# Two graph layers on eight cores: the five filling products behind TensorE's first eight are taken out

## The chip, the cores and the metric

The kernel runs on all 8 NeuronCores of one Trainium2 chip (two dies of four cores). The cores do not talk to each other. The metric is the device time of the slowest core, in microseconds (us). The time before is the median of three runs, 78.22 us.

## What is computed

The input is `x` and `adj`, 64 graphs of 128 nodes with 128 features each and a 128 x 128 adjacency. Two layers are applied, each to a layer norm with ReLU, and each is added to what went in:

```python
h = maximum(layernorm(x), 0)
agg = epsilon * h + adj @ h                    # layer 0
u = agg @ W1 + b1                              # 128 -> 512
u = silu(u * rsqrt(mean(u * u) + eps) * rms_weight)
x = x + u @ W2 + b2                            # 512 -> 128
h = maximum(layernorm(x), 0)
c = relu(bn1(conv1(h)))                        # layer 1: 1 tap, then 17 taps along the nodes
x_conv = relu(bn2(conv2(c)) + h)
s = h @ w_se.T + b_se
A = exp(-dist2(s, s)) * adj
x_nmp = A @ relu(h @ w_msg.T + b_msg)
x = x + gru_gates([x_conv, x_nmp], h)          # r, z, n
```

## The kernel before

Each core has 8 graphs, worked on as four pairs of graphs (`a` = 0 to 3; a pair is 256 columns), and later as two groups of four graphs (`g` = 0, 1). Every engine has one stream of instructions in an order that is written out by hand; semaphores say when an operand is there. All inputs are fetched at the start by SyncE, in the order x0, adj0, w1t, x1, adj1, w1, x2, adj2, x3, adj3, w2 and then layer 1's weights; the small vectors (`vec`, which hold epsilon and b1 among others) are fetched by ScalarE's queue.

TensorE's stream begins with `keep_warm(WARM)`, eight products of 512 columns of zeros with a matrix of ones, which start as soon as VectorE has written those two tiles and whose result nobody reads. Behind them, for pair 0:

- `bias_squares()` sums b1 squared over its 512 values, with four columns; it needs `vec`.
- `aggregate(0)` is adj times h for the two graphs of pair 0. It waits for `adj_eps` (GpSimd adds epsilon on the diagonal; that needs `vec` and adj0) and for `h1` (layer norm: VectorE, GpSimd, ScalarE, from x0).
- `gram_matrix()` makes W1 times its transpose from `w1t` in four products (the program has f32 products as two instructions each). ScalarE copies the result into `gram`.
- `quadratic(0)` multiplies `gram` with `agg`, which ScalarE has copied meanwhile. VectorE then forms `quad`.
- `mean_square(0)` sums `quad` over the features. From that the inverse root mean square of the hidden layer is known before the hidden layer itself is there.
- Then come `w1(0, 0)`, `aggregate(1)`, `w1(0, 1)`, `rms_rows(0)`, `quadratic(1)` and so on, the pairs interleaved.

`keep_warm` takes a number of products and a place in PSUM to write to, by default bank 7. The three further calls write to bank 5, which is used for messages much later. From `conv1` on the products of layer 1 are made in three parts each (high and low halves, lines 329, 330 and 333).

Of the kernel before, what the change touches and what calls it, by code (L numbers as in the profile page):

```python
# [78 lines left out]
def build(nc, lots, vectors, out):  # L79
    with ExitStack() as ctx:  # L80
# [82 lines left out]
        bank = [ctx.enter_context(nc.psum_tensor(f"bank{i}", [P, T], F32)) for i in range(8)]  # L163
# [163 lines left out]
        def _(pe):  # L327
# [11 lines left out]
            def keep_warm(products, ps=bank[7][:]):  # L339
                for _ in range(products):  # L340
                    nc.tensor.matmul(ps, warm_w[:], warm_x[:, 0:ps.shape[1]], start=True, stop=True)  # L341
# [9 lines left out]
            def gram_matrix():  # L351

                pe.wait_ge(raw_ready["w1t"], 16)
                for c in range(HC):
                    last = nc.tensor.matmul(bank[GRAM_BANK][:, 0:P + 1], w1t_block(c, P), w1t_block(c, P + 1), start=c == 0, stop=c == HC - 1)  # L355
                last.then_inc(gram_done, 1)

            def bias_squares():

                pe.wait_ge(const_ready, 1)  # L360
                pe.wait_ge(b1_squares_ready, 1)
                nc.tensor.matmul(bank[BIAS_BANK][:, 0:HC], mean_w[:].to_broadcast([P, P]), b1_squares[:], start=True, stop=True).then_inc(bias_squares_done, 1)

            def aggregate(a):
                pe.wait_ge(adj_eps_ready, a + 1)
                for j in range(2):
                    pe.wait_ge(h1_ready, 2 * a + j + 1)
                    last = nc.tensor.matmul(agg_ps(a)[:, graph(j)], h1[:, a % 2, j], adj_eps[:, a % 2, j], start=True, stop=True)  # L368
                last.then_inc(agg_done, 1)

            def quadratic(a):
                pe.wait_ge(gram_ready, 1)
                pe.wait_ge(agg_ready, a + 1)
                nc.tensor.matmul(quad_ps(a), gram[:, 0:P], agg[:, a], start=True, stop=True).then_inc(quad_done, 1)  # L374

            def mean_square(a):
                pe.wait_ge(const_ready, 1)
                pe.wait_ge(quad_ready, a + 1)
                for j in range(2):
                    last = nc.tensor.matmul(mean_square_ps(a)[:, j:j + 1], quad[:, a, graph(j)], mean_w[:], start=True, stop=True)  # L380
                last.then_inc(mean_square_done, 1)
# [168 lines left out]
            keep_warm(WARM)  # L550

            bias_squares()
            keep_warm(2, bank[5][:])
            aggregate(0)
            gram_matrix()
            keep_warm(1, bank[5][:])
            quadratic(0)
            keep_warm(2, bank[5][:])
            mean_square(0)
            w1(0, 0)  # L560
            aggregate(1)
# [800 lines left out]
```

## Time and profile before

| | |
|---|---|
| median of three runs | 78.22 us (78.19 to 78.23) |
| the profiled execution: time | 78.3 us |
| its span on the slowest core (core 6) | 76.5 us |
| spans of all cores | 75.5 to 76.5 us |
| TensorE busy | 69.8 us (91%) |
| VectorE, ScalarE, GpSimd busy | 49.9, 46.1, 20.8 us |

The span goes from the first to the last instruction of a core; times in rows are us from its start. PE is TensorE's products, PEld its weight loads, DVE VectorE, ACT ScalarE, POOL GpSimd. In the chain of work the time of a matmul is the time that it adds to the chain; in the timeline it is the time from start to end, with filling and draining, which overlaps its neighbours'.

### The profile page before, as it was taken

Reading aid. Unit: us, or ns where it says so; the run is one execution under the profiler, and the core shown is the slowest. Engines: PE = TensorE matmul, PEld = TensorE weight load, DVE = VectorE, ACT = ScalarE, POOL = GpSimd, SP = SyncE. Lnnn points to the kernel's source line nnn. Section 1 sums busy time; section 2 is a strip of 40 time slices with the busy share of each in tenths; the row PEclk is TensorE's granted clock in tenths of the full one; section 3 lists DMA queues with packets and bytes.
Section 4 is the critical chain, followed back from the end, with each engine's and each line's share of the span. In section 5 each row is a group of like instructions: output and inputs, shape, how many; then the busy total and the mean of one; then the engine's idle time right before and its main releaser. Section 6 shows DMA issues by size and latency. Waiting matters only on the chain.

```text
span 76.5 us, 1534 instructions; the slowest of 8 cores (75.5 to 76.5 us)
## 1 busy us (share of the span) xinstructions
PE 69.8 (91%) x474; PEld 64.0 (84%) x474; DVE 49.9 (65%) x155; ACT 46.1 (60%) x92; POOL 20.8 (27%) x39
## 2 busy tenths in 40 slices
PE   1999989999999999999999999998799999999900
PEld 1788768889998999899999999997799898878800
DVE  4832458999959999979287556013851339869870
ACT  3313424999958999844799960599243236093610
POOL 3074728995185900034100080000000250000000
PEclk9999999999999999999999999999999999999998
DMA  0969999950000000000000000000000000000304
GB/s 9 192 148 300 223 341 297 319 197 17 0 0 0 0 4 0 0 9 0 0 0 0 0 0 13 0 0 0 0 4 0 0 9 0 0 0 20 117 0 137
DMA packets 2744, 4.50 MB, mean 59 GB/s; under 512 B 432, under 2 KB 1712, under 8 KB 2736
## 3 DMA queue, kind: packets, MB, share of 16 engines
q1 hardware_dynamic: 2592, 4.39, 20.6%
q8 instruction: 4, 0.07, 0.4%
q14 instruction: 4, 0.03, 0.2%
q10 hardware_dynamic: 144, 0.01, 0.1%
HBM read 3.88 MB, written 0.52 MB: 58 GB/s over the span
## 4 chain that ended last, share of the span: by engine, by line
PE 88%; DVE 4%; issue 2%; ACT 1%; DVEq 1%
PE bank L330 14%; PE bank L333 14%; PE bank L329 14%; PE bank L404 10%; PE bank L395 9%; PE bank L341 6%; PE bank L368 3%; PE bank L374 3%; PE bank L458 3%; PE bank L450 2%; PE bank L443 2%; PE bank L380 2%; PE bank L355 1%; PE bank L419 1%; PE bank L387 1%
## 5 line engine op out<-in xcount | busy, mean ns | idle before, releaser
L329 PE MATMUL bank<-c_hi,w_hi 128*128 128x248 f32 (+3 forms) x52 | 15.3, 294 | 0.0
L330 PE MATMUL bank<-c_hi,w_lo 128*128 128x248 f32 (+3 forms) x52 | 14.8, 284 | 0.0
L333 PE MATMUL bank<-c_lo,w_hi 128*128 128x248 f32 (+3 forms) x52 | 14.7, 284 | 0.0
L329 PEld LDWEIGHTS bank<-c_hi,w_hi 128*128 128x128 f32 x52 | 9.8, 189 | 0.1
L330 PEld LDWEIGHTS bank<-c_hi,w_lo 128*128 128x128 f32 x52 | 9.8, 189 | 0.1
L333 PEld LDWEIGHTS bank<-c_lo,w_hi 128*128 128x128 f32 x52 | 9.9, 190 | 0.0
L404 PE MATMUL bank<-w_raw,v 128*128 128x128 f32 x64 | 8.6, 277 | 0.0
L395 PE MATMUL bank<-agg,w_raw 128*128 128x256 f32 x32 | 8.3, 382 | 0.0
L404 PEld LDWEIGHTS bank<-w_raw,v 128*128 128x128 f32 x64 | 8.0, 192 | 0.2
L1259 POOL TENSOR_TENSOR mix_even<-h,p 128x256 f32<-128x256 f32 x2 | 1.7, 861 | 22.6 <-ACT p L797 22.6
L341 PE MATMUL bank<-warm_x,warm_w 128*128 128x512 f32 x13 | 6.3, 618 | 1.6 <-DVE warm_w L1108 1.6
L749 ACT ACTIVATE v<-v,vec 128x256 f32<-128x256 f32 x16 | 7.5, 506 | 0.2
L996 DVE SCALAR_TENSOR_TENSOR v<-bank,vec,rms_row 128x256 f32<-128x256 f32 x16 | 7.0, 478 | 0.1
L949 DVE TENSOR_TENSOR w_lo<-w_raw,w_hi 128x544 fp32r<-128x544 f32 (+3 forms) x8 | 6.2, 784 | 0.9 <-ACT w_hi L728 0.9
L395 PEld LDWEIGHTS bank<-agg,w_raw 128*128 128x128 f32 x32 | 5.5, 191 | 0.5
L739 ACT ACTIVATE h<-x_in,shift,rstd 128x128 f32<-128x128 f32 x8 | 3.5, 487 | 3.2 <-POOL shift L1222 3.2
L341 PEld LDWEIGHTS bank<-warm_x,warm_w 128*128 128x128 f32 x13 | 3.6, 295 | 2.2 <-DVE warm_w L1108 1.6
L755 ACT ACTIVATE h_nodes<-x,shift,rstd 128x128 f32<-128x128 f32 x8 | 3.5, 486 | 3.1 <-POOL shift L1231 3.1
L1051 DVE SCALAR_TENSOR_TENSOR even_part<-bank,bn_scale,mix_even 128x256 f32<-128x256 f32 x2 | 1.0, 482 | 6.7 <-PE bank L333 4.3
L1226 POOL TENSOR_TENSOR rstd<-var,minus_half 128x2 f32<-128x2 f32 x4 | 2.8, 703 | 9.0 <-DVE var L968 9.0
L329 PE MATMUL bank<-h_hi,w_hi 128*128 128x256 f32 (+1 forms) x15 | 5.0, 336 | 0.0
L333 PE MATMUL bank<-h_lo,w_hi 128*128 128x256 f32 (+1 forms) x15 | 4.8, 318 | 0.0
(125 smaller groups left out, 167.2 us busy)
## 6 DMA issues: line engine op xcount, KB each, us to landing
w_raw<-lots SPq DMA_DIRECT2D x2, 544.0 KB, 9.5
x_in<-lots SPq DMA_DIRECT2D x4, 128.0 KB, 5.4
adj_in<-lots SPq DMA_DIRECT2D x4, 128.0 KB, 5.5
w_raw<-lots SPq DMA_DIRECT2D x1, 448.0 KB, 7.7
w_raw<-lots SPq DMA_DIRECT2D x1, 384.0 KB, 10.4
w_raw<-lots SPq DMA_DIRECT2D x1, 320.0 KB, 6.5
w_raw<-lots SPq DMA_DIRECT2D x1, 258.0 KB, 4.3
w_raw<-lots SPq DMA_DIRECT2D x1, 256.0 KB, 5.2
```

The source lines that it names most:

```text
L329: nc.tensor.matmul(out_ps, part(w_hi, name, block_), hi, start=first, stop=False)
L330: nc.tensor.matmul(out_ps, part(w_lo, name, block_), hi, start=False, stop=False)
L333: return nc.tensor.matmul(out_ps, part(w_hi, name, block_), lo, start=False, stop=last)
L341: nc.tensor.matmul(ps, warm_w[:], warm_x[:, 0:ps.shape[1]], start=True, stop=True)
L395: nc.tensor.matmul(hidden_ps(a, c), raw("w1", c), agg[:, a], start=True, stop=True).then_inc(w1_done[a], 1)
L404: last = nc.tensor.matmul(w2_ps(a)[:, graph(j)], v[:, a % 2, c, graph(j)], raw("w2", c), start=c == 0, stop=c == HC - 1)
L739: nc.scalar.activation(h1[:, a % 2, j], x_in[:, a, j], ACT.Relu, bias=shift1[:, a, j:j + 1], scale=rstd1[:, a, j:j + 1]).then_inc(h1_ready, 1)
L749: nc.scalar.activation(v[:, a % 2, c], v[:, a % 2, c], ACT.Silu, scale=col(f"rms_{c}")).then_inc(silu_ready[a], 1)
L755: nc.scalar.activation(h2_nodes[:, a, j], x1[:, a, j], ACT.Relu, bias=shift2[:, a, j:j + 1], scale=rstd2[:, a, j:j + 1]).then_inc(h2_nodes ...
L949: nc.vector.tensor_tensor(w_lo[:, at:at + n], w_raw[:, raw_at:raw_at + n], w_hi[:, at:at + n].bitcast(F32), ALU.subtract).then_inc(lo_read ...
L996: nc.vector.scalar_tensor_tensor(v[:, a % 2, c], hidden_ps(a, c), col(f"b1_{c}"), rms_row[:, a], ALU.add, ALU.mult).then_inc(v_ready[a], 1)
L1226: nc.gpsimd.tensor_tensor(rstd2[:, a], var2[:, a], minus_half[:], ALU.pow).then_inc(rstd2_ready, 1)
```

## The change

The three calls of `keep_warm` behind the first are left out, five products in all. Nothing takes their place, and no other engine's stream is changed.

```diff
             pe.wait_ge(warm_ready, 1)
             keep_warm(WARM)

             bias_squares()
-            keep_warm(2, bank[5][:])
             aggregate(0)
             gram_matrix()
-            keep_warm(1, bank[5][:])
             quadratic(0)
-            keep_warm(2, bank[5][:])
             mean_square(0)
             w1(0, 0)
             aggregate(1)
```

## Rows read from the trace of the kernel before

**Rows 1.** The page: span, clock row (tenths, 40 slices) and shares of the chain.

```profile
span 76.5 us, 1534 instructions; the slowest of 8 cores (75.5 to 76.5 us)
...
PEclk9999999999999999999999999999999999999998
...
PE 88%; DVE 4%; issue 2%; ACT 1%; DVEq 1%
```

**Rows 2.** The cores: span and mean granted clock.

```profile
core 0: 76.4 us, clock 0.995
...
core 6: 76.5 us, clock 0.997
```

**Rows 3.** Core 6, chain that ended last: start, us, what, instructions.

```profile
1.60 3.78 PE bank L341 x8
...
5.60 1.06 PE bank L341 x2
6.66 0.85 PE bank L368 x4
7.51 1.10 PE bank L355 x8
8.63 0.28 ACT gram L732
8.95 0.71 PE bank L374 x2
9.69 0.50 DVE quad L984
...
10.32 0.58 PE bank L380 x4
...
11.44 0.44 PE bank L368 x4
...
13.97 0.38 PE bank L380 x4
...
15.99 0.43 PE bank L374 x2
...
53.20 0.79 issue
```

**Rows 4.** Core 6, timeline: start, us, engine, line, operation [idle before].

```profile
5.25 0.72 POOL L1245 TENSOR_TENSOR adj_eps<-adj_in,eps_eye 128x256 f32<-128x256 f32 x1
...
8.35 0.48 PE L341 MATMUL bank<-warm_x,warm_w 128*128 128x512 f32 x1
...
9.30 0.81 PE L341 MATMUL bank<-warm_x,warm_w 128*128 128x512 f32 x2
```

**Rows 5.** Core 0's chain (three rows); weight loads of cores 0 and 3.

```profile
5.38 0.35 PE bank L362 x2
...
6.79 0.87 PE bank L368 x4
7.66 0.91 PE bank L355 x8
...
6.53 0.93 PEld L368 LDWEIGHTS bank<-adj_eps,h 128*128 128x128 f32 x4 [0.47 <-POOL adj_eps L1245]
...
6.50 0.93 PEld L368 LDWEIGHTS bank<-adj_eps,h 128*128 128x128 f32 x4 [0.46 <-POOL adj_eps L1245]
```

**Rows 6.** Core 5, TensorE's timeline at the start.

```profile
1.59 3.48 PE L341 MATMUL bank<-warm_x,warm_w 128*128 128x512 f32 x8 [1.59 <-DVE warm_w L1108]
...
6.28 0.78 PE L368 MATMUL bank<-adj_eps,h 128*128 128x128 f32 x4 [0.45 <-POOL adj_eps L1245]
```

**Rows 7.** The two products behind bias_squares, on core 2 and on core 6.

```profile
5.46 0.82 PE L341 MATMUL bank<-warm_x,warm_w 128*128 128x512 f32 x2
...
5.46 1.20 PE L341 MATMUL bank<-warm_x,warm_w 128*128 128x512 f32 x2
```

**Rows 8.** Core 6, end: busy us by engine, granted clock, DMA share, GB/s.

```profile
74.00:75.60 1.60, 0.00 (x0) 0.00 (x0) 0.18 (x1) 0.00 (x0) 0.00 (x0) 1.00 0.47 158
75.60:76.50 0.90, 0.00 (x0) 0.00 (x0) 0.00 (x0) 0.00 (x0) 0.00 (x0) 0.75 0.03 10
```

## The prediction

> **What bounds the kernel now.** I read the page first, then the chain of work that ended last, then TensorE's timeline at the start on every core, and last the clock at the end of the span. The chain lies on TensorE for 88% of the span of 76.5 us [rows 1]. From mean_square(0) at 10.32 us on, TensorE works without a gap worth naming until a single wait of 0.79 us at 53.20 [rows 3]. That wait is for the gather's operands, which come out of TensorE's own earlier products by way of ScalarE and VectorE, so it moves along with them and absorbs nothing. What the start loses or gains at mean_square(0) therefore reaches the end nearly whole. No transfer stands in the chain after the first products. The span of one execution is 76.5 us and its time 78.3 us, so 1.8 us lie around it; the median of the runs is 78.22, 0.08 below. I make sums against 78.3 and take the 0.08 off at the end. The time is that of the slowest of eight cores; cores 0 and 6 end within 0.1 us of each other [rows 2], so a gain that one of them lacks is no gain.
>
> **What is removed, first as work.** Five products of 512 columns go, at three places.
>
> The two behind bias_squares are in the chain: 1.06 us from 5.60 on core 6 [rows 3], with aggregate(0) right behind at 6.66. But aggregate(0) also needs adj_eps, which GpSimd finishes there at 5.25 + 0.72 = 5.97 [rows 4]. Without fillers TensorE would stand idle from 5.60 to 5.97 and the products could start at about 6.03 instead of 6.46, where the timeline has them start: a gain of 0.43 us at most, not 1.06. On core 0 the epsilon vector came later: the weight load of aggregate(0) waited for adj_eps until 6.53, although the fillers were there [rows 5]. Its gain is between nothing and 0.1 us, and I take nothing. Core 5 too waited 0.45 us for adj_eps behind its fillers [rows 6].
>
> The single filler behind gram_matrix starts at 8.35, the copy of gram ends at 8.63 + 0.28 = 8.91, and quadratic(0) starts at 8.95 [rows 3, 4]: 0.04 us behind the copy, so the filler is hidden under the copy and its removal is worth nothing. The two behind quadratic(0) start at 9.30 and are over at 10.11; VectorE's quad runs from 9.69 to 10.19 and mean_square(0) starts at 10.32 [rows 3, 4]: hidden too, nothing. No DMA, copy or semaphore goes with the five; nobody reads bank 5 between them, so no wait is added.
>
> So as work the change is worth 0.43 us on core 6 and 0 on core 0.
>
> **What is removed, as activity.** TensorE's clock has two levels, 1.2 and 2.4 GHz. The clock row of the page shows full speed from the start [rows 1], but the eight first products contradict it: 3.78 us for eight, 0.47 each [rows 3], where the two later ones take 0.81 together with their filling and draining [rows 4]. So the rise has to be read from durations: four products of aggregate take 0.85 us at the low level (6.66) and 0.44 at the full one (11.44) [rows 3], a factor of two. Each core rises at its own moment. Core 5 does so within its first eight (3.48 us instead of 3.78, so about 4.6) [rows 6]; core 2 at its two fillers, about 5.6 (0.82 us, where core 6 needs 1.20) [rows 7]; core 0 about 7.5, since its aggregate still takes 0.87 and its gram products no more than 0.91 [rows 5]; core 6 about 7.8, inside gram_matrix, which takes 1.10 there [rows 3]. On the late cores all of this came out of TensorE work with no gap since 1.60: core 6 had 6.2 us of it, core 5 had 3.0.
>
> The change ends this unbroken stretch with bias_squares, at 5.60 on core 6 and 5.73 on core 0 [rows 3, 5], before most cores have risen. Behind it come gaps: until adj_eps (0.4 us on core 6, 0.8 on core 0), during the gram copy (0.3), and during the drain and VectorE's quad (about 0.9, from 9.4 to 10.3) [rows 3 to 5]. The next unbroken work is w1(0, 0), at 11 or later. No row shows a rise behind such gaps, so I bound it. Lower bound of the harm: the rise comes at the same moments as before, price nothing. Upper bound: it comes only out of unbroken work from w1(0, 0) on; core 5, the earliest, had 3.0 us of that behind it, so I price 3.0 us more at the low level, up to about 15.
>
> "TensorE: Matmul & The Clock Gate", section "What's actually happening" in the Trainium skill, says that the low clock is the default and that sustained activity lifts it; the late rises after unbroken work above agree with that. The same section ties the return to the low clock to idleness, and here the rows agree as well: the clock is still full in a stretch of 1.6 us with TensorE idle and falls only in the next [rows 8]. By the first rule alone the sum below holds; by the second alone a gap of under 1 us would change nothing and the time would be 78.2.
>
> I take a rise at about 11 to 12, where the gaps end, which is between the ends and nearer to no one core's row. The price on core 0, whose products from gram on ran at the full level:
> - gram_matrix: eight instructions of the same kind as two aggregates, 2 x 0.87 = 1.74 instead of 0.91 [rows 5]: +0.83.
> - quadratic(0): 0.43 of streaming at the full level (15.99) [rows 3], doubled: +0.43.
> - mean_square(0): 0.38 for the four at the full level (13.97) [rows 3], doubled: +0.38.
> - aggregate(0) was at the low level already: 0. Start: 0.
>
> Together +1.64. On core 6: -0.43 for the start, 1.70 - 1.10 = +0.60 for gram, then +0.43 and +0.38: +0.98. Core 0 becomes the slowest: 78.3 - 0.1 + 1.64 = 79.84, less 0.08: **79.8 us**. ScalarE's and VectorE's steps keep their lengths, since only TensorE has this clock. Where the stall goes: aggregate(1) and everything behind it start by that much later.
>
> **Rivals.**
> 1. The clock rises as before, and the late cores bind. For it: gaps of under 1 us, and a clock that stays up through the wait at 53.20 and through 1.6 us of idleness at the end. Against it: those are a risen clock, not one that has yet to rise. Core 0 gains nothing, so 78.3 - 0.1 to 78.3, less 0.08: 78.1 to 78.2, no change.
> 2. Faster: the clock rises as before, and no core is late with its epsilon vector. Place: the two fillers ahead of aggregate(0). On core 6 the earlier start puts another 0.43 us of gram's work ahead of the rise at 7.8, where half of it is lost, so 0.22 to 0.43 us are gained: 77.8 to 78.0. It decides from the point where all slow cores have adj_eps by about 6.0; against it, three of eight (0, 3 and 5) had not [rows 5, 6].
> 3. Much slower: the rise takes unbroken work from w1(0, 0) on. Core 0 then runs from about 12 to 15 at half speed, 3.0 us for 1.5 us of work: 79.84 + 1.5 less 0.08 = 81.3. For it: every row of a rise lies in unbroken work. Against it: cores of very different moments, so that some phase of its own plays a part besides.
>
> **Numbers.** Forecast 0.45, rival 1 0.20, rival 2 0.14, rival 3 0.21. The forecast's own range: a rise behind gram_matrix costs 0.83 (79.0), one at 12 with all terms and 0.2 for stretched weight loads 80.0. For 8 in 10 the range goes from 78.0, which leaves out rival 2, to 81.3, which takes in most of rival 3. A difference of 0.2% is 0.16 us, about what the runs can tell from no change: faster 0.14, same 0.20, slower 0.66.
>
> **What would show it.** Right: on most cores gram_matrix takes about 1.7 us, quadratic(0) is some 0.4 us longer, and 128-column products from aggregate(1) on change from 0.21 to 0.11 us each only behind that. As work: aggregate(0) starts on adj_eps on every core, and quadratic(0) and mean_square(0) still start within 0.05 us of the gram copy and 0.15 us of quad. The prediction is wrong if gram_matrix is at full speed on the slowest core (rivals 1 and 2), or if the w1 products of pair 0 and aggregate(2) are still at half speed (rival 3).

## The result: slower by 5.1%, more than was forecast

The median of the changed kernel is 82.22 us (four runs, 82.04 to 82.33) against 78.20 before. The ratio is 1.0509, with a 95% interval of 1.0489 to 1.0529. The forecast was 79.8, with a range of 78.0 to 81.3: the way is right, the size is not. (The comparisons leave out runs in which one die is slower than the other; a core that misses its rise can look like that in the spans, so the times of single runs are given where that matters.)

The cores of the profiled execution: span and mean granted clock.

```profile
core 1: 77.5 us, clock 1.000
...
core 4: 80.4 us, clock 0.994
...
core 6: 75.8 us, clock 1.000
```

Before, all eight lay between 75.5 and 76.5 us [rows 1, 2]. Now they fall into three groups: four at 75.8 to 76.2, three at 77.4 to 77.6, and core 4 at 80.4. The other three timed executions show the same three groups with other cores in them: of 32 spans, 16 are at 75.5 to 76.3, ten at 77.1 to 77.9 and six at 80.3 to 80.5. Each execution had at least one of the last, and the metric is the slowest core. So the change made half of the core spans no slower than before, and the time 4 us longer.

The chain of the slowest core, core 4 (start, us, what, instructions), which answers to [rows 3]:

```profile
5.26 0.69 POOL adj_eps L1242
...
6.00 1.22 PE bank L368 x4
7.22 1.73 PE bank L355 x8
...
8.97 0.28 ACT gram L729
...
9.29 1.24 PE bank L374 x2
...
11.18 0.98 PE bank L380 x4
12.17 1.06 PE bank L395 x2
13.23 0.85 PE bank L368 x4
14.08 0.85 PE bank L395 x2
14.94 0.43 PE bank L387 x2
15.36 0.85 PE bank L374 x2
16.21 1.71 PE bank L395 x4
17.92 0.43 PE bank L380 x4
18.35 0.55 PE bank L368 x4
```

And the same stretch of core 6, the fastest of that execution:

```profile
6.29 0.78 PE bank L368 x4
7.08 0.91 PE bank L355 x8
...
8.33 0.71 PE bank L374 x2
...
9.69 0.58 PE bank L380 x4
10.27 0.54 PE bank L395 x2
10.81 0.44 PE bank L368 x4
```

Line by line, core 4 takes twice core 6's time wherever TensorE sets the time: gram_matrix 1.73 against 0.91, w1(0, 0) 1.06 against 0.54, aggregate(1) 0.85 against 0.44. It is at 1.2 GHz to about 18, through the w1 products that end at 17.92, and at the full level from aggregate(2) at 18.35 on. Core 6 rose within its first eight products, which take 3.48 us there against core 4's 3.78. The clock column says 1.000 on average for core 6 and 0.994 for core 4: it misses the low stretch at the start here too.

Against the chain of before [rows 3], aggregate(2) starts on the slowest core 4.00 us later (18.35 against 14.35), and the span is 3.9 us longer. All of the loss thus arises ahead of 18.4 us, and next to nothing of it (0.1 us) is given back.

TensorE's timeline on core 4 shows the gaps that are no longer filled (in brackets the idle time ahead, and what ended it):

```profile
6.00 1.22 PE L368 MATMUL bank<-adj_eps,h 128*128 128x128 f32 x4 [0.40 <-POOL adj_eps L1242]
...
9.29 1.22 PE L374 MATMUL bank<-agg,gram 128*128 128x256 f32 x2 [0.36 <-ACT gram L729]
11.18 0.98 PE L380 MATMUL bank<-mean_w,quad 128*128 128x1 f32 x4 [0.67 <-DVE quad L981]
```

Together 1.43 us of idle time, on a core that ends 3.9 us later.

### The profile page after: what moved, and what is told of

The parts are those of the page before. It is cut to its first block, busy times and chain, and to the rows that moved or that the text cites. A ratio compares the mean times of both kernels' runs of the same rounds, so it can differ in the third digit from the quotient of the medians.

```text
span 80.4 us, 1524 instructions; the slowest of 8 cores (75.8 to 80.4 us)
## 1 busy us (share of the span) xinstructions
PE 72.7 (90%) x469; PEld 66.4 (83%) x469; DVE 49.9 (62%) x155; ACT 45.9 (57%) x92; POOL 20.7 (26%) x39
## 4 chain that ended last, share of the span: by engine, by line
PE 83%; DVE 7%; issue 3%; POOL 2%; ACT 1%; DVEq 0%; POOLq 0%
PE bank L333 13%; PE bank L329 13%; PE bank L330 13%; PE bank L395 11%; PE bank L404 9%; PE bank L368 4%; PE bank L374 4%; PE bank L380 3%; PE bank L458 3%; PE bank L450 2%; PE bank L443 2%; PE bank L355 2%; PE bank L387 1%; PE bank L412 1%; PE bank L419 1%
## 5 line engine op out<-in xcount | busy, mean ns | idle before, releaser
L395 PE MATMUL bank<-agg,w_raw 128*128 128x256 f32 x32 | 10.2, 448 | 0.0
L395 PEld LDWEIGHTS bank<-agg,w_raw 128*128 128x128 f32 x32 | 6.6, 227 | 0.7
L341 PE MATMUL bank<-warm_x,warm_w 128*128 128x512 f32 x8 | 3.8, 649 | 1.6 <-DVE warm_w L1105 1.6
L1232 POOL TENSOR_TENSOR rms<-mean_sq,minus_half 128x2 f32<-128x2 f32 x4 | 2.8, 694 | 8.7 <-DVE mean_sq L986 8.7
L721 ACT COPY agg<-bank 128x256 f32<-128x256 f32 x4 | 1.5, 368 | 5.9 <-PE bank L368 5.9
```

The costliest lines, as they stand in the source:

```text
L395: nc.tensor.matmul(hidden_ps(a, c), raw("w1", c), agg[:, a], start=True, stop=True).then_inc(w1_done[a], 1)
```

## The experiments

Each run is compared with runs of the kernel before on the same chip; their medians were 78.28 to 78.33 us.

**Which fillers matter.** Four arrangements of the five.

`no_first_pair`:

```diff
             bias_squares()
-            keep_warm(2, bank[5][:])
             aggregate(0)
```

> The two products behind bias_squares are taken out, the one behind gram_matrix and the two behind quadratic(0) stay. Theory A (the first pair joins the first eight to the unbroken work out of which the late cores rise; the later three only shorten the harm): the slowest core rises at about 11 instead of 18, gram_matrix and quadratic(0) at the low level, and the filler behind gram, at the low level 0.43 us, no longer fits under the 0.3 us of the copy: 79.6 to 80.2 us. Theory B (the gap around quad is what keeps the clock low, so the last pair alone matters): 78.1 to 78.5. Theory C (every filler counts by its length, two of five): 78.2 + 2/5 x 4.0 = 79.8 too, so this run tells B from the others.

Measured: 79.44 us, ratio 1.0153 (1.0112 to 1.0194). Theory B's time is out; 79.44 is 0.16 below theory A's span, and theory C's 79.8 is not excluded by it. Core 0 in the chain:

```profile
7.56 1.72 PE bank L355 x8
9.28 0.43 PE bank L341
9.71 1.14 PE bank L374 x2
...
11.50 0.58 PE bank L380 x4
```

gram_matrix is at the low level (1.72), the single filler does not fit under the copy and stands in the chain with 0.43 us, and mean_square(0) is at the full level again. Four of the eight cores look like this, and none of the eight is still low behind quad. In all four executions the slowest span is 77.8 us, so no core is in the group above 80.

`only_first_pair`:

```diff
             gram_matrix()
-            keep_warm(1, bank[5][:])
             quadratic(0)
-            keep_warm(2, bank[5][:])
             mean_square(0)
```

> The two products behind bias_squares stay, the three later ones are taken out. Theory A: all cores rise by about 7.8 as before, a risen clock stands the later gaps, and the three were hidden: 78.1 to 78.3 us. Theory B (the gap around quad matters): 80 to 82.3. Theory C (three of five by length): 78.2 + 3/5 x 4.0 = 80.6.

Measured: 78.27 us, ratio 0.9997 (0.9973 to 1.0021). In eight of ten runs the three later fillers are worth nothing, and theories B and C are out. Core 4's chain (quadratic(0) starts 0.04 us behind the copy's end, mean_square(0) 0.14 behind quad, as before):

```profile
8.58 0.28 ACT gram L730
...
8.90 0.71 PE bank L374 x2
...
9.64 0.49 DVE quad L982
...
10.27 0.58 PE bank L380 x4
```

These eight lie between 78.02 and 78.70; the other two are 79.62 and 82.21. The profiled run is the last, in which core 1 alone was late (80.4 us); it is told under what was not expected.

`only_last_pair`:

```diff
-            keep_warm(2, bank[5][:])
             aggregate(0)
             gram_matrix()
-            keep_warm(1, bank[5][:])
             quadratic(0)
             keep_warm(2, bank[5][:])
```

> Only the two products behind quadratic(0) stay. Theory A: late cores still miss the early rise and find the next one behind gram_matrix and the filled gap of quad, at about 11: 79.3 to 80.2 us; a worst core that rises only at 18 as without any filler would give 82.2. Theory B: 78.1 to 78.5. Theory C (three of five taken out): 80.6.

Measured: 79.58 us, ratio 1.0177 (1.0154 to 1.0199), as theory A has it. TensorE's timeline on core 6:

```profile
9.33 1.22 PE L374 MATMUL bank<-agg,gram 128*128 128x256 f32 x2 [0.36 <-ACT gram L730]
9.99 1.18 PE L341 MATMUL bank<-warm_x,warm_w 128*128 128x512 f32 x2
11.22 0.58 PE L380 MATMUL bank<-mean_w,quad 128*128 128x1 f32 x4
```

Here the two fillers find the core still low, as they do not in the kernel before: they close the gap around quad, and mean_square(0) behind them is at the full level (0.58 us, where core 4 of the changed kernel takes 0.98). Every core of this profile is up by then, and the slowest of the 32 spans is 77.9 us. So without the first pair the gap around quad matters after all: with it filled, here and in `no_first_pair`, none of 64 spans is above 80, against six of 32 in the changed kernel, with it open. Two fillers behind bias_squares bring the time down by 3.95 us, the same two behind quadratic(0) by 2.64, and the three later ones add nothing to the median of the first two. The count of fillers does not set the gain.

`ten_in_front`:

```diff
-WARM = 8
+WARM = 10
```

on the changed kernel, so no filler behind the first block.

> No filler behind the first block, but that has ten products instead of eight, so the same two products stand ahead of bias_squares, which comes about 0.85 us later. Theory A (unbroken work counts, its place does not): all cores rise by about 8: 78.0 to 78.6 us. A theory by which the place behind bias_squares matters (the gap ahead of aggregate(0) must be filled where it is): 79.5 to 82.3.

Measured: 78.39 us (ten runs, 78.09 to 78.79), ratio 1.0026 (1.0001 to 1.0050). The place behind bias_squares is not what matters; that a core which has not risen works on until aggregate(0) starts, at about 6.3 us, is.

**How much of it is needed.** `one_behind_bias` has `keep_warm(1, ...)` behind bias_squares and none later.

> One product behind bias_squares instead of two, none later. Theory A (what counts is whether the late cores rise ahead of gram_matrix's end): the gap ahead of aggregate(0) is nearly closed on cores with adj_eps at 6.0 us and stays about 0.45 us long on those with adj_eps at 6.5, so between the pair and none: 78.2 to 79.6 us. Theory D (any gap at all ahead of aggregate(0) costs the late cores their rise as with none): about 82.

Measured: a median of 79.66 us over ten runs, which lie apart: 78.15 and 78.37; 79.39 to 79.76 (five); 82.20 to 82.45 (three). The ratio of 1.0001 rests on the two lowest alone, so it says little; the median is 1.38 above before's. It lies 0.06 above theory A's span, and theory D's 82 is met by three of ten runs: neither tells it whole. The cores fall into the same three groups as in the changed kernel, only with fewer in the two later ones: of 80 spans, nine at 77.6 to 78.1 and three at 80.4 to 80.6. The slowest core of the profile is core 4 (80.6 us):

```profile
6.42 1.22 PE bank L368 x4
7.64 1.73 PE bank L355 x8
...
9.72 1.24 PE bank L374 x2
...
11.61 0.98 PE bank L380 x4
```

Its rows are those of core 4 of the changed kernel to 0.01 us, 0.42 us later.

`no_filler_at_all` takes out the first eight as well.

```diff
-            keep_warm(WARM)
-
             bias_squares()
             aggregate(0)
```

> The first eight products are taken out as well, so TensorE's first work is bias_squares. Theory A (with the eight alone the worst of eight cores gets nothing out of them, it rises only out of the unbroken work behind w1(0, 0)): the slowest core as with the eight alone, 81.8 to 82.6 us, but now most cores are that slow. Theory E (the eight still help the slowest core): 83 and more.

Measured: 82.55 us (four runs, 81.42 to 82.77), ratio 1.0507 (1.0447 to 1.0567), the same as with the eight alone (1.0509). In the profiled execution (81.42) the fastest core takes 76.9 and not 75.8. So the eight alone help most cores, and hardly the one that counts.

**Whether place matters, the other way round.** `pair_behind_mean_square` has only two fillers, where no gap follows:

```diff
             mean_square(0)
+            keep_warm(2, bank[5][:])
             w1(0, 0)
```

> Only two products, behind mean_square(0), where no gap follows: they lie in the work that was already unbroken. Theory A (only fillers ahead of the late cores' early rise, or in a gap, help): the worst core stays low as with none and pays 0.43 to 0.85 us for them besides: 82.2 to 83.1 us. Theory C (two fillers anywhere give two fifths back): 80.6.

Measured: 82.92, 82.90 and 81.60 us, and 90.80 in a run in which cores 0 to 3 had a mean granted clock of 0.83 to 0.87, which is left aside; no ratio is given. Theory A's span holds two of the three; in the run of 81.60 the slowest core took 79.8 us. Core 2, the slowest of the profiled run (82.92):

```profile
11.64 0.98 PE bank L380 x4
12.62 1.06 PE bank L341 x2
13.68 0.85 PE bank L395 x2
...
17.52 1.17 PE bank L395 x4
18.69 0.34 PE bank L380 x4
```

The pair costs its 1.06 us in the chain and the rise is where it was, during the w1 products, between 17.5 and 18.7. Theory C, with 80.6, is out once more.

**A shorter way up.** `early_pair` starts the first block sooner and keeps the pair alone:

```diff
-            nc.vector.memset(warm_x[:].bitcast(F32), 0.0)
             nc.vector.memset(warm_w[:].bitcast(F32), 1.0).then_inc(warm_ready, 1)
+            nc.vector.memset(warm_x[:].bitcast(F32), 0.0).then_inc(warm_ready, 1)
...
             pe.wait_ge(warm_ready, 1)
+            for _ in range(5):
+                nc.tensor.matmul(bank[7][:, 0:P], warm_w[:], warm_w[:], start=True, stop=True)
+            pe.wait_ge(warm_ready, 2)
             keep_warm(WARM)
```

> The pair behind bias_squares as before, the three later ones out, and the first block starts about 0.4 us earlier: the matrix of ones is written first, and five products of 128 columns use it as both operands until the wide tile of zeros is written. Theory A (the slowest core is set by its moment of rise, and more unbroken work ahead of it moves the latest rise forward): the latest rise at about 7.3 instead of 7.8, 77.9 to 78.1 us. Rival F (the latest rise does not depend on when the first block starts): 78.2 to 78.3.

Measured: 78.56 us (nine runs, 78.30 to 78.74), ratio 1.0040 (1.0024 to 1.0056): slower by 0.4%, against theory A's 77.9 to 78.1 and 0.26 above rival F's span. The edit did not do what it was for. Core 0:

```profile
1.06 1.33 PE bank L551 x5
2.38 3.52 PE bank L341 x8
...
7.18 0.73 PE bank L368 x4
```

Five products of 128 columns took 1.33 us, 0.27 each, and pushed the first block from 1.60 to 2.38, so the pair ends at 7.18 instead of 6.66 [rows 3]. Whether an earlier block brings the late cores up earlier is not shown by it.

`early_one` is the same with `keep_warm(1, ...)` behind bias_squares.

> As the run with the earlier start, but with one product behind bias_squares instead of two. Theory A: aggregate(0) starts up to 0.4 us earlier on cores with adj_eps at 6.0 us, and the earlier start makes up for some of the missing product: 77.7 to 78.6 us. Rival F: the same as the run with one product and the late start.

Measured: 78.34 us (twelve runs, eleven at 78.21 to 78.64 and one of 80.20), ratio 1.0019 (1.0002 to 1.0037). It lies in theory A's span, well below the 79.66 of one product with the late start; that the small products made up for the missing one is argued, not shown. No gain over before.

`eleven_bias_later` puts the work together in another way, on the changed kernel:

```diff
-WARM = 8
+WARM = 11
...
-            bias_squares()
             aggregate(0)
             gram_matrix()
+            bias_squares()
             quadratic(0)
```

> Eleven products in the first block, no other filler, and bias_squares moved behind gram_matrix, where TensorE waits for the gram copy. Theory A: the unbroken work goes on to about 6.3 us, aggregate(0) starts 0.1 to 0.3 us earlier than before on all cores, the latest rise is no later: 77.9 to 78.2 us. Rival: bias_squares does not fit under the copy, or the late cores miss their rise: 78.4 and more.

Measured: 78.28 us (twelve runs, 77.97 to 78.85), ratio 1.0007 (0.9985 to 1.0029): no change. Core 7:

```profile
1.60 5.06 PE bank L341 x11
6.66 0.89 PE bank L368 x4
```

Eleven products at the low level end at 6.66, where the pair behind bias_squares ended before [rows 3], so nothing was gained on a core that rises late; I had counted them as ending at 6.3.

`eleven_bias_later_early` has in addition the tile of ones written by GpSimd:

```diff
-            nc.vector.memset(warm_x[:].bitcast(F32), 0.0)
-            nc.vector.memset(warm_w[:].bitcast(F32), 1.0).then_inc(warm_ready, 1)
+            nc.vector.memset(warm_x[:].bitcast(F32), 0.0).then_inc(warm_ready, 1)
...
+            nc.gpsimd.memset(warm_w[:].bitcast(F32), 1.0).then_inc(warm_ready, 1)
             nc.gpsimd.memset(eye[:], 0.0).then_inc(eye_zeroed, 1)
...
-            pe.wait_ge(warm_ready, 1)
+            pe.wait_ge(warm_ready, 2)
```

> As the run with eleven products, and the tile of ones is written by GpSimd beside VectorE's tile of zeros, so the first block starts about 0.15 us earlier. Theory A: another 0 to 0.15 us: 77.8 to 78.2 us. Rival: the earlier block ends earlier and leaves a longer gap on the cores with a late adj_eps, some of which then rise late: 78.4 and more.

Measured: 78.23 us, ratio 0.9997 (0.9981 to 1.0013): no change. No version beats the kernel before.

## Why the prediction was wrong, step by step

- **The fillers as work: right.** aggregate(0) starts 0.05 us behind adj_eps on core 4 (5.95, 6.00), and on every core it is adj_eps that it waits for. The run with the first pair alone shows that the three later ones are hidden.
- **The price of a product at the low level: right.** gram_matrix was put at 1.74 and took 1.73 us; mean_square(0) at +0.38 and took 0.40 more than on core 6; quadratic(0) at +0.43 and took 0.53 more, of which 0.10 lies outside the streaming that was priced. One expectation missed: gram_matrix is low on four of the eight cores (1, 2, 4 and 7), not on most.
- **That the rise comes late: right.** Moving or keeping the first pair, with nothing else changed, moves the time between 78.3 and 82.2.
- **The step that failed: "I take a rise at about 11 to 12, where the gaps end".** It is nearly right for three of the eight cores (1, 2 and 7), which rise a little sooner, between 10.3 and 11.2. Core 1 is one of them:

```profile
7.67 1.73 PE bank L355 x8
...
9.74 0.99 PE bank L374 x2
...
11.38 0.58 PE bank L380 x4
```

Its gram_matrix is low, quadratic(0) half and half, mean_square(0) full; its span is 77.5 us. But the slowest core counts, and that rose at 18. The forecast has no term for what lies between w1(0, 0) and mean_square(1). On core 4 these took, against core 6 of the same execution (0.54, 0.44, 0.43, 0.22, 0.57, 0.86 and 0.38 us in its chain): +0.52 (w1), +0.41 (aggregate), +0.42 (w1), +0.21 (rms_rows), +0.28 (quadratic), +0.85 (two w1), +0.05 (mean_square): 2.74 us. With the terms that were there (the earlier start and its aggregate -0.29, gram_matrix 1.73 - 1.10 = +0.63, quadratic(0) +0.53, mean_square(0) +0.40, all against core 6 of before) the sum is 4.01, and measured are 4.00 at aggregate(2).
- **The third rival was the right one, and its bound too low.** It had the core low from w1(0, 0) on, but for 3.0 us, after core 5's unbroken work [rows 6]. Core 4 worked without a gap from w1(0, 0) at 12.17 on and was low until about 18, 5.8 us. The row of the earliest core is no upper bound for the latest. Of this rival's sign one half came, w1 of pair 0 at half speed; aggregate(2) is back at the full level.
- **The chance was taken over the wrong thing.** 0.21 for the third rival is near what one core does (6 of 32 spans are in the late group, ten in that of cores 1, 2 and 7). But eight cores draw in each execution, and none is late only with a chance of (26/32) to the eighth power, 0.19, if they draw independently (an estimate from these spans). The likeliest outcome of the slowest of eight is the late one.

Which core is late changes: in the four executions of the changed kernel the cores above 80 us were 4; 3; 5 and 7; 1 and 7. "TensorE: Matmul & The Clock Gate", section "What you observe" in the Trainium skill, says that the moment of transition shifts from run to run, by 500 ns either way. That it shifts agrees with these spans, but its size does not: within one execution core 6 rose inside its first eight products, before 5.1 us, and core 4 at about 18.

What stays open: why one core out of several with the same work takes its rise by 11.2 and another not before 18. Core 7 has core 4's start to 0.01 us, with the same idle times (0.40, 0.36 and 0.67 us) and gram_matrix and quadratic(0) at the low level, and yet its mean_square(0) is at the full level, 0.58 us against 0.98:

```profile
11.18 0.58 PE L380 MATMUL bank<-mean_w,quad 128*128 128x1 f32 x4 [0.67 <-DVE quad L981]
```

So the gaps make a late rise possible and do not by themselves bring it about. The runs show that it differs from execution to execution, and that with the gap ahead of aggregate(0) closed, or that around quad, no core stayed low from its start to 18; not by what the chip decides it.

## What to carry to other kernels

Two products whose result nobody reads lay in the chain here with 1.06 us and were still worth 4 us, because they carried TensorE without a gap to the moment at which the clock rose; look at the durations of like products on every core before such a product is called waste. In a kernel timed by the slowest of eight cores, price the worst core and not the likeliest one. In eight of ten runs the first two of the five fillers did as well as all five. Whether the three others guard against a lost clock is open: of 65 runs of the six versions without them that keep the time of the kernel before, three took more than 79 us, one of them 82.21; of 72 runs of the kernel before eight did, the highest 80.24.

## What was not expected of the hardware

A risen clock was lost within the start. In the run of 82.21 us with the first pair alone, the weights of gram_matrix came late on core 1:

```profile
6.45 0.69 PE L368 MATMUL bank<-adj_eps,h 128*128 128x128 f32 x4
8.69 1.16 PE L355 MATMUL bank<-w_raw 128*128 128x129 f32 x8 [1.54 <-DMA w_raw<-lots]
```

The core had risen (aggregate 0.69 us), and the granted clock of the stretches shows the fall and the second rise (busy us by engine, then the clock):

```profile
6.70:10.00 3.30, 1.60 (x12) 1.22 (x11) 0.95 (x6) 0.49 (x2) 0.01 (x1) 1.00 0.83 258
10.10:16.80 6.70, 5.93 (x18) 4.68 (x19) 2.83 (x17) 1.80 (x6) 4.54 (x9) 0.50 0.92 320
16.90:20.00 3.10, 3.10 (x21) 2.67 (x19) 2.69 (x11) 2.50 (x8) 1.36 (x3) 1.00 0.03 11
```

TensorE worked 1.60 us of 3.30 and then ran 6.7 us at half speed. gram_matrix, behind the idle time of 1.54 us, was still at the full level (1.16 us, where a low core takes 1.93 in the timeline); the clock fell after it, between 10.00 and 10.10. The prediction had only the end of the kernel to go by, where the clock stayed up through an idle stretch of 1.6 us [rows 8]; the start shows that a wait about as long can be followed by a fall. The profiled execution of `early_one` (80.20 us) had a fall on core 4 too, with 0.41 us of waiting for adj_eps and 0.91 for the weights. Against that, core 6 of the changed kernel kept its clock through waits of 1.01, 0.36 and 0.67 us, so the length of one wait does not decide it. The Trainium skill, "TensorE: Matmul & The Clock Gate", section "What's actually happening", ties the return to the low clock to idleness; these rows agree, with TensorE idle for 1.70 of the 3.30 us ahead of the fall. Whether the later fillers would have prevented the fall, or shortened the low stretch behind it, is open: the weights come late in some executions only, and no profile shows that in the kernel before.
